# Fewer, larger transfers, roots as powers on GpSimd, and input products in another bank, in a two-block transformer kernel

**Trace summary.** The page is one execution under the profiler, slowest core; times in us unless marked ns, Lnnn a source line. Parts: engine busy times, 40 slices in busy tenths (PEclk is TensorE's granted clock), DMA queues, the critical chain, the costliest instruction groups (busy, mean ns, idle before and its releaser), DMA issues.

```text
span 2108.0 us, 44725 instructions
## 1 busy us (share of the span) xinstructions
PE 1488.3 (71%) x14736; PEld 1112.7 (53%) x14736; DVE 1140.5 (54%) x2926; ACT 959.6 (46%) x1846; POOL 816.0 (39%) x1177
## 2 busy tenths in 40 slices
PE   3533678767687878787878887788888888887600
PEld 2321445545454656565756665566666666666500
DVE  4543556656666465546556555556566665333322
ACT  2331444435444554545545555356564644544400
POOL 2320415234243214141414141435635466455644
PEclk8666888898898989999988999899989999999955
DMA  6986223132232324243433333365545445466633
GB/s 173 297 242 160 76 51 106 43 85 71 52 102 65 94 88 132 55 128 74 131 71 114 89 122 70 101 136 165 149 102 153 129 129 177 138 193 194 177 96 95
DMA packets 469703, 254.28 MB, mean 121 GB/s; under 512 B 233136, under 2 KB 456944, under 8 KB 469488
## 3 DMA queue, kind: packets, MB, share of 16 engines
q1 hardware_dynamic: 393040, 169.62, 30.1%
q0 software_dynamic: 22784, 54.55, 9.4%
q10 hardware_dynamic: 53664, 27.26, 4.4%
HBM read 123.09 MB, written 127.93 MB: 119 GB/s over the span
## 4 chain that ended last, share of the span: by engine, by line
PE 23%; SPq 18%; POOL 16%; issue 15%; DMA 11%; DVE 8%; ACT 6%; ACTq 2%; DVEq 0%; POOLq 0%
SPq L627 7%; PE s3r L1637 5%; POOL rows_d L886 5%; SPq L637 4%; DMA yard<-y_d,slot 4%; POOL yard L930 4%; SPq L616 4%; ACTq L1167 2%; POOL h3l L910 2%; DMA xn<-o_d 2%; PE s2m L1637 2%; PE s3r L1940 2%; SPq L662 1%; PE s3r L1961 1%; DMA yard<-base_d 1%
## 5 line engine op out<-in xcount | busy, mean ns | idle before, releaser
L910 POOL TENSOR_TENSOR h3l<-th,h3h 96x256 f16<-96x256 f32 (+2 forms) x272 | 189.4, 699 | 643.2 <-ACT h3h L1136 640.6
L1486 DVE SCALAR_TENSOR_TENSOR th<-th,s3r 96x256 f32<-96x256 f32 (+2 forms) x272 | 112.7, 414 | 295.1 <-ACT th L1131 292.7
L930 POOL DMA_INDIRECT yard<-y_d,slot x192 | 190.9, 994 | 86.7 <-DVE yard L1522 40.1
L886 POOL DMA_INDIRECT rows_d<-rows,slot x192 | 188.1, 980 | 80.0 <-issue 74.3
L1136 ACT CAST h3h<-th 96x256 f16<-96x256 f32 (+2 forms) x272 | 110.0, 405 | 196.1 <-DVE th L1492 108.0
L1637 PE MATMUL s3r<-yard,xg 128*128 128x128 f16 x1728 | 161.4, 225 | 33.3 <-issue 18.9
L1363 DVE TENSOR_REDUCE m<-s2r 128x3 f32<-128x384 f32 x256 | 133.6, 552 | 93.9 <-PE s2r L1817 92.7
L1522 DVE SCALAR_TENSOR_TENSOR yard<-yard,share 128x256 f32<-128x256 f32 x192 | 99.9, 521 | 146.9 <-DMA yard<-y_d,slot 142.6
L1637 PE MATMUL s3r<-yard,xu 128*128 128x128 f16 x1728 | 162.6, 222 | 0.4
L1123 ACT COPY yard<-s3r 128x1024 f16<-128x1024 f16 x144 | 145.7, 1012 | 34.1 <-PE s3r L1961 33.5
L1089 ACT ACTIVATE weights<-s2r 128x384 f32<-128x384 f32 x256 | 113.5, 489 | 82.5 <-PE s2r L1860 81.3
(11 more groups left out here) (329 smaller groups left out, 3748.2 us busy)
## 6 DMA issues: line engine op xcount, KB each, us to landing
yard<-rows_d SPq DMA_DIRECT2D x144, 256.0 KB
y_d<-yard SPq DMA_DIRECT2D x144, 256.0 KB
rows_d<-share ACTq DMA_DIRECT2D x26, 1024.0 KB, 10.5
part_d<-part SPq DMA_DIRECT2D x32, 512.0 KB, 3.2
stacks<-part_d SPq DMA_DIRECT2D x192, 64.0 KB
va<-v_d SPq DMA_DIRECT2D x512, 8.0 KB
land<-part_d SPq DMA_DIRECT2D x96, 64.0 KB
part<-part_d SPq DMA_DIRECT2D x96, 64.0 KB, 3.0
```

Of the source, the lines that this page charges most:

```text
L886: g.indirect_dma_start(rows_d[k % 2][:, :], bass.IndirectOffsetOnAxis(ap=slot4[:, it, t, j:j + 1], axis=0), rows2[:, t, :, :].rearrange("p ...
L910: g.tensor_tensor(h3l[0:m, n % 2, :], th3[0:m, n % 2, :], h3h[0:m, n % 2, :], ALU.subtract).then_inc(sem("low3"), 1)
L930: g.indirect_dma_start(got4[:, n % RING4, :], None, y_d[k][:, :], bass.IndirectOffsetOnAxis(ap=slot4[:, b, t, j:j + 1], axis=0)).then_inc( ...
L1486: v.scalar_tensor_tensor(h, h, 1.0, bk[0:m, 0:2 * P], ALU.add, ALU.mult).then_inc(sem("gate3"), 1)
```

**Starting point.**

- profiled execution: 2109.76 us, span 2108.0 us
- TensorE / VectorE / ScalarE / GpSimd busy: 71% / 54% / 46% / 39%
- TensorE busy, 700 to 1100 us: 319.73 of 400 us
- TensorE busy, 1780 to 2108 us: 171.72 of 328 us
- granted TensorE clock, 300 to 700 / 700 to 1100 us: 0.88 / 0.91 of full speed
- busy share of the DMA engines, 0 to 150 / 700 to 1100 us: 0.84 / 0.36
- zeroing transfers: 26 of 1024 KB

**Task.**

```python
xn = _layernorm(x)                       # (x - m) / sqrt(v + eps)
q, k, v = split(xn @ w_qkv)              # each reshape(B, 16, S, 16), no transpose
attn = softmax(tri_or_NEG + q k^T / 4)
x = x + (attn @ v).reshape(B, S, E) @ w_out + ffn(xn)
xn = _layernorm(x)
c = layernorm(xh Wdkv) * ln_g + ln_b     # per head, latent width 64
x = x + latent_attention(xh, c) @ Wo.T + bo + experts(xn) + shared(xn)
```

**Patch.** The 32 value loads of an item become 8 and its 16 result stores become 8: one per row within a head's block, over 16 strided partitions, in place of one per column group (and half). The value tile's layout follows. The three roots of an item are no longer square roots on ScalarE and reciprocals on VectorE but a power of -0.5 on GpSimd; the one for the keys gets its 1/L from an extra VectorE instruction. The four input products of an item use the middle bank in turn with the second block's eight uses, no longer the two attention banks. Each zeroing transfer waits for the one before it, in a stream of its own. A copy of the projection moves from VectorE to ScalarE. All five order strings are new (not shown).

```diff
-            vv = one(v_d, it).rearrange("b (h j r) (c d) -> j c r (b h) d", j=2, r=R8, d=HD)
-            for c in range(C):
-                for j in range(T):
-                    sp.dma_start(va1[c * R8:(c + 1) * R8, j, :, 0:HD], vv[j, c]).then_inc(sem("va1_loaded"), 16)
+            vv = one(v_d, it).rearrange("b (g r) (c d) -> r c (b g) d", r=R8, d=HD)
+            for r in range(R8):
+                sp.dma_start(va1[r:P:R8, :, :, 0:HD].rearrange("p h j d -> p (h j) d"), vv[r]).then_inc(sem("va1_loaded"), 16)
                 yield
...
-            ov = one(o_d, it).rearrange("b (g r) (c d) -> c r (b g) d", r=R8, d=HD)
-            for c in range(C):
-                sp.dma_start(ov[c], on1[c * R8:(c + 1) * R8, :, :, :].rearrange("p h j d -> p (h j) d")).then_inc(sem("o1_saved"), 16)
+            ov = one(o_d, it).rearrange("b (g r) (c d) -> r c (b g) d", r=R8, d=HD)
+            for r in range(R8):
+                sp.dma_start(ov[r], on1[r:P:R8, :, :, :].rearrange("p h j d -> p (h j) d")).then_inc(sem("o1_saved"), 16)
...
+        def root(gp, it, mv, name):
+            gp.wait_ge(*event(name, it, 5))
+            nc.gpsimd.tensor_tensor(mv[:, :, 1], mv[:, :, 1], less_half[:, :].to_broadcast([P, T]), ALU.pow).then_inc(sem(name + "_root"), 1)
...
+            g.tensor_tensor(rt2[:, :, :], rt2[:, :, :], less_half[:, :].unsqueeze(2).to_broadcast([P, T, H]), ALU.pow).then_inc(sem("root2"), 1)
...
-        def root(act, it, mv, name):
-            act.wait_ge(*event(name, it, 5))
-            nc.scalar.sqrt(mv[:, :, 1], mv[:, :, 1]).then_inc(sem(name + "_root"), 1)
...
-            act.wait_ge(*event("var2_made", it, 1))
-            s.activation(rt2[:, :, :], rt2[:, :, :], ACT.Sqrt, scale=1.0 / L).then_inc(sem("root2"), 1)
...
             def zero(k, i):
...
+                if i:
+                    act.wait_ge(*event(f"zeroed{k}", None, 16 * i))
...
-            v.reciprocal(mv[:, :, 1], mv[:, :, 1]).then_inc(sem(name), 1)
...
-                pe.wait_ge(*free1(it, U1[u]))
-                bk = ring1[U1[u] % 2]
+                pe.wait_ge(*emptiedm(it, "x1"))
+                pe.wait_ge(*freem(it, u + "1"))
+                bk = mid
```

More of the change, by code:

```diff
@@ L52 @@
[L52 to L55, removed]
+        "11111111155555555555551055555555000111111111121028130082401111111110288010308111111111121802801300281111111110"
@@ new lines @@
+        "28810003811111111112108281002380111111111028800108333133111111111332333333333323088333333103300333313831111111"
+        "11233333033233133880333003313111118113311233333033213883330003383131111111113233333381328303313832330001113311"
+        "11113323388331333803310332003311111111133333832383330833331303333300333334431333111111111323333333033323388334"
+        "14033330033331811111133111332333343343301823338330003383313311111111123333143343382338331333382333344333332338"
+        "83333333333833433433333333333333333333334334333333333333334334333333333333334334333383333333333433433333333333"
@@ L56 @@
+        "434344444444401234678"
     ),
     "gp": (
[L58 to L61, removed]
@@ L62 @@
-        "42434343443444333773773373423333334344434434443444333444434434443444343334434443444344344433344344434443443444"
-        "33344344434443443444333443444344434434444444444444444444444444444444444444444444444444444444012345677"
+        "55555553355335533355550555533333323322007332773733333233220023477337773333323322007733777332333323322200377737"
+        "73333332332200777377332333323233200332777773333333322332332333330033773737337333333333232330023332377337737333"
+        "33333323233200323377337773333333223237733773333700323333223323233773737373333003333332233233773737337323333003"
@@ L64 @@
+        "33344344434443443434333444433434433432323433240043323443773377373344443344343433443444322332444433423300377373"
+        "77344343344433443322334244443477337733732434343343444332232344434443444344377373737334423343333344434434443443"
+        "44333434434443443444344333443443444344344434333443443444344434434333443443444344434344334444444444444444444444"
+        "44444444444444444444444444444444444444444440012345677"
     ),
     "act": (
-        "55556656533353353335333355511150501311313505113311315051551355555555555551131113031332111122232200233012311313"
@@ L82 @@
-        "333333333330011234788"
+        "75556575565653733353335335335375555711151051505131730113111173301331313117331317727111112712111132771211121003"
+        "73131011713130373033733333378828888888282888873828828882788003370337030731113311371111111111113171331313888388"
+        "88888888888888882811181122111132121111123300311011101303333333333328888888888228888838288288288800333030301111"
+        "11131113111111111113888883388838888838833838888281111282181131212111213311300110111130303333323388838838883288"
@@ new lines @@
+        "28888282888238833830080800111111111111111111188818818333388333883338383383333883383333288333323328383332833233"
+        "32333833338333003333333033031113113313311301131131133131313131133133333333333888338838338832883383828328883828"
+        "23338838233330080333831113113313101131331133113130113113131333333333333338883883383882338833838823238882328833"
+        "82338830038308111311313331313011110113133311311311338888833838833388383883833383283888832823338322338323331131"
+        "11111131311331131111113133330033033303888308832383883388328288333883828823883823338333833333333311131131131133"
@@ new lines @@
+        "11111111311388813881338300883308838308830383338328338383388328233333382332383323333333333333333333333330038888"
+        "80888033333113331133133113301131313131133133133311311331333388338333388338883388333883338332333332323333322333"
+        "32338003383333033303111131311313313131313113101131131313333333333333388833883838838838338832388383288332838383"
+        "32328323383331113311330031130311101131101311331131313333333338883883838833883838833338823888382833328113113312"
+        "32181311381231133133113313131133131333333333333333888238833388888228883233838238338838838233833338333333333333"
@@ L83 @@
+        "33333333333333333333333388833888888833333333333333333383333333388333333333333333333333333333883333833338833338"
+        "83333333333333833333333333333338333333333333333383333333333333333333333333333333333333333333333333333330011234"
+        "788"
     ),
     "dve": (
-        "16555516111611553111311111155311313335555000550330553055155353311111111111111111111122232220020307027322307737"
-        "38088388188838888888883173111111111111181111121213282002080280272372230777303883881888388883888888317311111111"
@@ new lines @@
+        "18111111111182822322200200723722310077071338838888888888888878331133121122123112118212117211228110080011301730"
+        "30778878833888888818888878111131131111111813113111121228238220020072732231077701308888888888888888738333231122"
+        "32131228200700211231132181018101171101111887887788888888888878111133133131381313321122233211232732112238113831"
+        "31000030337113108837807373888883138388881883811871313111313321122323181210020023172323213118011810373370773888"
+        "83188888838818811838183711131311113113232212313821120020031217223810383073370887887883881888838888781111311131"
@@ new lines @@
+        "13111831113212212131281282372137223777333881888888880088188380083380703032322112132181321272132281138113117111"
+        "31113881788737888883888888818733003001030303833211322123123823827327223111377371113881881881883881881881838173"
+        "13810000333010033343444434434134443431113133181111431443311821143221234324432003210072312283301144371414043883"
+        "88077788388338818888838187113143411413111343114111431114482432242434121328278323142237003440043037038878807881"
+        "88388888883838711131444131113141141113148113121142214232328782344427242343177733888818888883888883878333444234"
@@ L100 @@
+        "43223244228327344323482443843447443238878877883888838888838783443333333443443444344344343338434443444344344433"
+        "33443444384434438444333344434434443443443333443443444344434434444444444444444444444444444444444444444444444444"
+        "44444444444001123478"
     ),
     "pe": (
-        "66111611133111331111111133331333311100113313101331113101333111111130131331111111111111111111211212233232200037"
-        "11213101113133088138181811838381881188180881833817333388111188118118118118118118218182818118212800023321132172"
@@ new lines @@
+        "33883118811881188118811881881188117181331133131318383881111811811818118118181181181288211811121211332112132117"
+        "11210001011101331033888888888888888878333333333281111828118381288118211833821821182382118811800017033001188113"
+        "11883118811818811881181818811817813313388111188118131818118311381381183182138128111812182133121321121711211000"
+        "11011113310880888888888888887383333323382833883823111882882128281332811381138000181081107111101188881881118181"
```

(162 more changed lines are left out.)

84 lines of the change are left out of this document (15 added, 69 removed), and 6 rows, old and new, of the table PER.

**Forecast.** The prediction took the steady part as bound by order, not one full engine, with sync-queue issuing at 18% of the chain. Queue and root savings of up to 200 us, about half kept (110 us), gave 2000 us, range 1915 to 2085.

**After the run.** New time over old: 0.9072, so faster.

The changed kernel took 1917.85 us (median of 9 runs, 1910.03 to 1927.59) against 2115.78 us for the kernel before (10 runs): a ratio of 0.9072, 95% interval 0.9046 to 0.9099, or 198 us less. The profiled execution has a span of 1922.5 us.

The account below looks back on a forecast made before the run.

Parts of the forecast that it names:

- About 11 us less on the queue in each item.: Sync queue: 8 stores and 8 loads would take 3.4 and 3.6 us, not 6.64 and 11.68; 180 us in all.
- Most of these should vanish: some 60 to 115 us of ScalarE time.: ScalarE: most table loads of 1.28 us, at the roots and following exponentials and tanh, go, saving 60 to 115 us.
- The 40 to 60 us put on the path: ScalarE: two or three of the vanished table loads an item were on the path, 40 to 60 us.
- GpSimd's power ... perhaps 1 us each.: GpSimd: power and semaphore hop, priced by no row, give back perhaps 1 us each, three an item.
- the 20 to 30 that were forecast: Roots leaving ScalarE: net gain of 20 to 30 us after GpSimd's powers give some back.
- a danger of 4 us an item: Strongest opposite case: front products queued in the middle bank and orders waiting on slow powers add 4 us an item, for 2140 us.
- I keep about half: 110 us less.: Whole kernel: of up to 200 us off the path about half stays, since TensorE at 80% leaves little room.
- The last 330 us: End of the kernel, where rows are gathered and mixed: forecast to hardly change.

**Why the prediction was right, and which of its terms were not.**

The forecast was 2000 us (1915 to 2085), with a chance of 0.87 for faster by over 0.5%; the kernel took 1917.85, 198 us less, at the edge of the range. The direction held, and so did the mechanism: waits for work outside TensorE were taken off the path. The sizes of four terms did not hold. That the time fell inside the range at all is luck: a loss of some 80 us that the forecast did not see stood against gains that it put too low. Without that loss the kernel took 1837.12 us, far below the range.

- **The main cause.** Three waits were taken off the path. In the kernel before, with nothing else changed: 8 loads and 8 stores an item in place of 32 and 16 took 87 us off (2026.5); a copy in place of the roots, so that ScalarE loads no tables, 54 us (2059.7); zeroing transfers taken out of one burst 22 us (2091.45). All three together took 163 us (1951.23), the sum of the parts. The fewer, larger transfers are the largest part that a run shows. The rest of the 198 us is a difference of two larger terms, a gain of about 100 us that no run splits and a loss of about 80; both are below.
- **"About 11 us less on the queue in each item."** The sync queue did bind: its share of the chain that ended last fell from 18% to 4%, and TensorE's wait for the reloaded attention result from 49.2 us to 2.4. (That reload feeds the middle's first product, not the second attention, as the prediction had it.) But the price of a new issue was taken from another transfer at 0.45 us and measured 0.63, so 48 issues of 18.3 us an item became 16 of about 10.5: 7.8 us less, not 11. Of the 125 us that this makes in 16 items, 87 reached the end. With the many small transfers put back into the changed kernel, 47 us came back (1965.34): the new orders hide part of the queue.
- **"Most of these should vanish: some 60 to 115 us of ScalarE time."** Right: with the roots replaced by a copy, 90 table loads of 1.28 us became one. The 40 to 60 us put on the path held as well: 54.
- **"GpSimd's power ... perhaps 1 us each."** This is the step that failed most. The guess stood on no row, and its sum does not come out either: three powers of 1 us in 16 items are 48 us, which leaves next to nothing of 40 to 60, not the 20 to 30 that were forecast. For the norms, with 2 elements a partition, the power took 0.78 us in the mean; for the keys, with 32, it took 5.43 us, VectorE waited 69.6 us for it over the run, and the next item's norm queued behind it. With that power cut to 2 elements a partition the kernel took 1837.12 us, 81 us less. With that one root back on ScalarE, table loads and all, it took 1871.95, 46 us less. Moving the keys' root to GpSimd was a loss hidden in a large gain.
- **The zeroing was not in the sum.** ScalarE stood still for 42 us behind 11 issues of about 3.8 us in the kernel before, and a share of 2% for that line stood in the chain from which the prediction read.
- **New orders of the stages and the middle bank for the input products entered only as a danger of 4 us an item.** No such loss shows. From the kernel before with the three edits named first and its zeroing spread thin over four items (1941.34) to the changed kernel with the keys' power cut to 2 elements (1837.12) are 104 us of gain. At least 43 of them are not zeroing: by so much the gap between the two kernels grows from the eighth item's start to the last item's, when neither zeroes any more. The rest of the difference holds the norms' powers, the reciprocals gone from VectorE and a copy moved from it to ScalarE too, and nothing splits it between orders and bank: that these two made most of the 104 us is argued, not shown.
- **"I keep about half: 110 us less."** This halving was the second failing step: TensorE at 80% busy was taken to leave little room. It went to 87% (349.93 of 400 us between 700 and 1100 us), at a granted clock of 0.96 in place of 0.91. Its own work shrank while it was kept busier: the same 14,736 products took 1445 us of it over the run in place of 1488. The last 330 us stayed, as forecast.

The balance, from the runs: 2114, less 173 for the three edits with the zeroing spread thin, less some 104 for the rest, plus 81 for the long power, makes 1918. It closes by construction, since the last two terms are both measured from the run with the short power; it is a summary and proves nothing more.

**What to carry to other kernels.**

When a chain runs through the issuing of transfers, count issues an item and take the price of an issue of the same shape, since another transfer's price misleads: here 0.63 us for a load or store of 64-byte pieces over 16 strided partitions, against 0.32 to 0.37 for one over 8 neighbouring partitions, and still 87 us gained by having a third as many. Before moving a function to an idle engine, time it there at its real size: an engine with time to spare is still on the path when its result is waited for, as here with nearly the whole 5.43 us of the keys' power. When several parts of a change are put into the old kernel one by one and they add up, what is left over belongs to the parts that weren't tried, and one large gain may hold a loss worth taking out.

**What was not expected.**

- A power of 32 elements a partition on GpSimd took 5.43 us and one of 2 elements 0.70 to 0.78 us, about 0.16 us for each further element if the price is straight between these two sizes (4.73 us over 30, an estimate). ScalarE's root of the same 32 took 0.23 us, and an ordinary GpSimd operation on two inputs of that size 0.25.
- With the zeroing moved between exponentials, ScalarE's queue took two transfers of 1 MB at 0.52 and 1.92 us and held the engine for 3.50 us at the third; the next, 9 us later, cost 0.52 us again.
- The granted clock of TensorE rose as waits were removed: 0.869 of full speed over the run before the change, 0.906 after it, 0.925 with the short power; the same 14,736 products kept it busy 1488, 1445 and 1409 us.
